# Setup of the transform tables reordered, first row transform handed over differently, and 14 matmuls of the tables repeated into an unread bank

### Which function is being tuned?

```python
# x: (4, 32, 256, 256) float32, alpha: scalar, w: (32, 64), weight: (32, 32, 5, 5)
def _frft_1d(x, a):                      # chirp-z form along the last axis, N = 256
    x = ifftshift(x); n = arange(N) - N // 2
    c1 = exp(-1j * PI * n**2 * tan(a * PI / 4) / N)
    c2 = exp(-1j * PI * n**2 / (N * sin(a * PI / 2)))
    y = ifft(fft(x * c1) * c2)
    return fftshift(y * c1 / sqrt(abs(sin(a * PI / 2)) + 1e-12))

# layer 0: group norm (16 groups), transform along both axes, |Y| and angle(Y)/PI, 1x1 mix, residual
Y = _frft2d(_gn(x).astype(complex64), alpha, alpha)
x = x + einsum('oc,bchw->bohw', w, concatenate([abs(Y), angle(Y) / PI], axis=1))
# layer 1: group norm, 5x5 convolution with reflected padding, residual
x = x + conv5x5_reflect(_gn(x), weight)
```

### What was edited?

In the setup on VectorE, independent small steps are no longer chained one by one by a semaphore, and the sine polynomial takes one fused instruction for each term. TensorE signals `setup_mm` after each of the three table products. ScalarE makes the two scaled copies of the first half of each product. VectorE works product by product (`turned`, `summed`) and scales set 0 of the statistics between them, and ScalarE rounds the high part of `Grow` (`rows_table_hi`). The statistics of channels 4 to 7 and the scaling of `mixw` come after `Grow` is ready; `sum1` of set 1 comes behind `first(0)`, and `mean1(1)` and `var1(1)` move into the loop. Between the table products and the wait for `Grow`, TensorE repeats one matmul of the tables 14 times into PSUM bank 7, which nobody reads. In the last stages `rows_out` on ScalarE comes ahead of `tall_hi`.

```diff
--- before.py
+++ after.py
@@ -124,7 +124,7 @@
         gn2 = sb("gn2", [P, 2, 16])
         wmax = sb("wmax", [P, 3])
 
-        names = """consts_in dft_in mats_in w_in setup_p setup_v setup_a setup_mm g_ready parts_done gcol_hi gcol_lo gcol_ready gfull_hi gfull_lo gfull_ready sum_ready mid_ready mid_in link
+        names = """consts_in dft_in mats_in w_in setup_p setup_v setup_a setup_mm g_ready gcol_hi gcol_lo gcol_ready gfull_hi gfull_lo gfull_ready sum_ready setup_t grow_hi mid_ready mid_in link
             st1_bn st1_v st1_p st1_read st1_a link1 norm_done fold_first fold_done raw_hi raw_lo
             s1_mm z_hi z_lo zmid_in0 zmid_in1 s2_mm odd_done y_free sq_done sum_done r_done d_done p_done rec_done q_done u_done sgn_done ang_done
             pol_out0 pol_out1 pol_out2 pol_out3 mix_mm x1_done st2_done
@@ -228,6 +228,9 @@
             return (part, *(Gcol[:, t, base + n:base + 3 * n].rearrange("p (i n) -> p i n", i=2) for t in range(2)))
 
         g_rows = [full.rearrange("p (i n) -> p i n", i=2) for full in (g_sum, parts[:, 2, :])]
+
+        def table_work(j):
+            return [part_tmp[:, 4 * j + n, :] for n in range(4)] + [parts[:, j, 0:256], parts[:, j, 256:512]]
 
         def minus_im(j):
             base, _, n = GCOL[j]
@@ -490,10 +493,22 @@
             act.wait_ge(S["setup_v"], 2)
             A.activation(grid[:, 1, :], grid[:, 1, :], ACT.Sin).then_inc(S["setup_a"], 1)
 
-            root_of_variance1(0)
+            act.wait_ge(S["setup_v"], 3)
+            for j in range(3):
+                act.wait_ge(S["setup_mm"], j + 1)
+                A.activation(part_tmp[:, 4 * j, :], psum[:, j, 0:256], ACT.Copy, scale=sc[:, 12 + j // 2:13 + j // 2])
+                A.activation(part_tmp[:, 4 * j + 1, :], psum[:, j, 0:256], ACT.Copy, scale=sc[:, 14 + j // 2:15 + j // 2])\
+                    .then_inc(S["setup_t"], 1)
+                if j == 1:
+                    root_of_variance1(0)
+
+            def rows_table_hi(j):
+                act.wait_ge(S["sum_ready"], j + 1)
+                A.activation(Grow[:, 0, j], g_rows[j], ACT.Copy, scale=ROW_SCALE / G_SCALE).then_inc(S["grow_hi"], 1)
+
+            rows_table_hi(0)
 
             def full_table_hi():
-                act.wait_ge(S["sum_ready"], 1)
                 for k, rows in enumerate(g_rows):
                     ins = A.copy(Gfull[:, 0, k, 1:3, :], rows)
                 ins.then_inc(S["gfull_hi"], 1)
@@ -617,6 +632,7 @@
 
             for n in range(FIRST, LAST + 2):
                 if n == 0:
+                    rows_table_hi(1)
                     full_table_hi()
                     full_table_minus()
                 if n == 4:
@@ -629,10 +645,10 @@
                     root_of_variance2(stat2_at(n, 2))
                 if channel(n - 2):
                     squares(n - 2)
+                if chunk_at(n, -2) is not None:
+                    rows_out(chunk_at(n, -2), 1)
                 if tall_at(n, 1) is not None:
                     tall_hi(tall_at(n, 1))
-                if chunk_at(n, -2) is not None:
-                    rows_out(chunk_at(n, -2), 1)
                 if channel(n - 4):
                     angle(n - 4)
                 if channel(n):
@@ -718,32 +734,30 @@
             link(V.tensor_scalar(a, sc[:, 0:1], float(np.float32(1e-4)), float(np.float32(2.0 - 1e-4)), ALU.max, ALU.min))
             y, z, acc = ang_s[:, 0, :], ang_s[:, 1, :], ang_s[:, 2, :]
             link(V.tensor_scalar(sc[:, 2:3], a, PI, None, ALU.mult))
-            link(V.tensor_scalar(y[:, 0:1], sc[:, 2:3], 0.5, None, ALU.mult))
+            V.tensor_scalar(y[:, 0:1], sc[:, 2:3], 0.5, None, ALU.mult)
             link(V.tensor_scalar(y[:, 1:2], sc[:, 2:3], 0.25, None, ALU.mult))
+            V.tensor_scalar(sc[:, 3:4], y[:, 0:1], -1.0, PI, ALU.mult, ALU.add)
             link(V.tensor_scalar(y[:, 2:3], y[:, 1:2], -1.0, HALF_PI, ALU.mult, ALU.add))
+            V.tensor_scalar(sc[:, 3:4], sc[:, 3:4], PI_LOW, None, ALU.add)
             link(V.tensor_scalar(y[:, 2:3], y[:, 2:3], HALF_PI_LOW, None, ALU.add))
-            link(V.tensor_scalar(sc[:, 3:4], y[:, 0:1], -1.0, PI, ALU.mult, ALU.add))
-            link(V.tensor_scalar(sc[:, 3:4], sc[:, 3:4], PI_LOW, None, ALU.add))
             link(V.tensor_tensor(y[:, 0:1], y[:, 0:1], sc[:, 3:4], ALU.min))
             link(V.tensor_tensor(z, y, y, ALU.mult))
             fact = [-1 / 6, 1 / 120, -1 / 5040, 1 / 362880, -1 / 39916800, 1 / 6227020800, -1 / 1307674368000]
-            link(V.tensor_scalar(acc, z, fact[6], fact[5], ALU.mult, ALU.add))
-            for f in fact[4::-1]:
-                link(V.tensor_tensor(acc, acc, z, ALU.mult))
-                link(V.tensor_scalar(acc, acc, f, None, ALU.add))
-            link(V.tensor_tensor(acc, acc, z, ALU.mult))
+            link(V.tensor_scalar(acc, z, fact[6], None, ALU.mult))
+            for f in fact[5::-1]:
+                link(V.scalar_tensor_tensor(acc, acc, f, z, ALU.add, ALU.mult))
             link(V.tensor_tensor(acc, acc, y, ALU.mult))
+            th, kk = grid[:, 0, :], grid[:, 1, :]
+            V.tensor_scalar(th, th, PI, None, ALU.mult)
             link(V.tensor_tensor(acc, acc, y, ALU.add))
+            V.tensor_scalar(sc[:, 6:7], acc[:, 0:1], float(W), None, ALU.mult)
+            V.tensor_scalar(sc[:, 8:9], acc[:, 0:1], 1e-12, None, ALU.add)
             link(V.reciprocal(sc[:, 4:5], acc[:, 2:3]))
+            V.reciprocal(sc[:, 7:8], sc[:, 6:7])
+            V.reciprocal(sc[:, 9:10], sc[:, 8:9])
             link(V.tensor_tensor(sc[:, 5:6], acc[:, 1:2], sc[:, 4:5], ALU.mult))
-            link(V.tensor_scalar(sc[:, 6:7], acc[:, 0:1], float(W), None, ALU.mult))
-            link(V.reciprocal(sc[:, 7:8], sc[:, 6:7]))
-            link(V.tensor_scalar(sc[:, 8:9], acc[:, 0:1], 1e-12, None, ALU.add))
-            link(V.reciprocal(sc[:, 9:10], sc[:, 8:9]))
-            th, kk = grid[:, 0, :], grid[:, 1, :]
-            link(V.tensor_scalar(th, th, PI, None, ALU.mult))
-            link(V.tensor_scalar(th[:, 0:2], th[:, 0:2], sc[:, 5:6], 1.0 / W, ALU.mult, ALU.mult))
-            link(V.tensor_scalar(th[:, 4:260], th[:, 4:260], sc[:, 5:6], 1.0 / W, ALU.mult, ALU.mult))
+            V.tensor_scalar(th[:, 0:2], th[:, 0:2], sc[:, 5:6], 1.0 / W, ALU.mult, ALU.mult)
+            V.tensor_scalar(th[:, 4:260], th[:, 4:260], sc[:, 5:6], 1.0 / W, ALU.mult, ALU.mult)
             link(V.tensor_scalar(th[:, 2:4], th[:, 2:4], sc[:, 7:8], None, ALU.mult))
             link(V.tensor_scalar(kk, th, float(1 / (2 * np.pi)), ROUND, ALU.mult, ALU.add))
             link(V.tensor_scalar(kk, kk, ROUND, None, ALU.subtract))
@@ -768,51 +782,47 @@
             for m in range(4):
                 channel_stats(m)
             spread1(0)
-            dve.wait_ge(S["setup_v"], 3)
+            rc, rs = cos_[:, 4:260], sin_[:, 4:260]
+            rows = g_rows
+
+            def turned(j):
+                t0, t1, ur, ui, gr, gi = table_work(j)
+                dve.wait_ge(S["setup_t"], j + 1)
+                V.scalar_tensor_tensor(ur, psum[:, j, 256:512], sc[:, 14 + j // 2:15 + j // 2], t0, ALU.mult, ALU.add)
+                link(V.scalar_tensor_tensor(ui, psum[:, j, 256:512], sc[:, 12 + j // 2:13 + j // 2], t1, ALU.mult, ALU.subtract))
+                V.tensor_tensor(gr, ur, rc, ALU.mult)
+                V.tensor_tensor(t1, ui, rs, ALU.mult)
+                V.tensor_tensor(gi, ui, rc, ALU.mult)
+                link(V.tensor_tensor(t0, ur, rs, ALU.mult))
+
+            def summed(j):
+                t0, t1, ur, ui, gr, gi = table_work(j)
+                V.tensor_tensor(gr, gr, t1, ALU.add)
+                return V.tensor_tensor(gi, gi, t0, ALU.subtract)
+
+            def rows_table_lo(j):
+                dve.wait_ge(S["grow_hi"], j + 1)
+                return V.scalar_tensor_tensor(Grow[:, 1, j], rows[j], ROW_SCALE / G_SCALE, Grow[:, 0, j], ALU.mult, ALU.subtract)
+
+            turned(0)
+            mean1(0)
+            turned(1)
+            summed(0)
+            link(summed(1))
+            var1(0)
+            V.tensor_tensor(g_sum, parts[:, 0, :], parts[:, 1, :], ALU.add).then_inc(S["sum_ready"], 1)
+            scale1(0)
+            turned(2)
+            summed(2).then_inc(S["sum_ready"], 1)
+            rows_table_lo(0)
+            rows_table_lo(1).then_inc(S["g_ready"], 1)
+            for m in range(4, 8):
+                channel_stats(m)
+            dve.wait_ge(S["link1"], LINKS1)
+            spread1(1)
             dve.wait_ge(S["mats_in"], 48)
             V.tensor_scalar(mixw[:, 0, :], mixw[:, 0, :], sc[:, 9:10], 1.0 / (ROW_SCALE * G_SCALE), ALU.mult, ALU.mult)
             link(V.tensor_scalar(mixw[:, 1, :], mixw[:, 1, :], -2.0 / float(np.pi), None, ALU.mult))
-            for m in range(4, 8):
-                channel_stats(m)
-            dve.wait_ge(S["setup_mm"], 1)
-            rc, rs = cos_[:, 4:260], sin_[:, 4:260]
```

(69 more changed lines are left out.)

### Where does the old version spend its time?

One profiled execution on the slowest core, in us unless ns is written; L12 is line 12 of the kernel. 1 busy time (PEld: TensorE's weight loads), 2 busy tenths in 40 slices (PEclk: granted clock), 3 DMA queues, 4 the chain that ended last, 5 costly groups with the idle time before them and its releaser, 6 DMA issues.

```text
span 1787.9 us, 24686 instructions
## 1 busy us (share of the span) xinstructions
PE 1674.3 (94%) x8209; PEld 847.5 (47%) x8209; DVE 1321.2 (74%) x1805; ACT 1277.2 (71%) x1755; POOL 1299.3 (73%) x1100
## 2 busy tenths in 40 slices
PE   2889999988998899999999999999999999998999
PEld 1334434444553455555555555555554544443444
DVE  7687878789888999777789999778789844443222
ACT  1488888877888899777778999777778972223431
POOL 1477777767777898878777889878777883335873
PEclk8999999999999999999999999999999999999999
DMA  4122223278764246777743346777632359973431
GB/s 135 43 78 100 89 89 106 84 271 290 268 222 137 94 141 231 247 250 261 273 135 124 124 137 243 257 262 255 232 111 85 117 186 336 353 256 113 140 128 65
DMA packets 224669, 315.85 MB, mean 177 GB/s; under 512 B 17648, under 2 KB 158496, under 8 KB 224544
## 3 DMA queue, kind: packets, MB, share of 16 engines
q1 hardware_dynamic: 224544, 314.28, 51.8%
HBM read 179.11 MB, written 134.74 MB: 176 GB/s over the span
## 4 chain that ended last, share of the span: by engine, by line
PE 68%; DVE 14%; ACT 10%; issue 6%; POOL 2%; DMA 0%; ACTq 0%; SPq 0%; POOLq 0%; DVEq 0%
PE psum L1143 22%; PE psum L1099 12%; PE psum L1088 12%; PE psum L1122 11%; PE psum L1167 7%; ACT L574 3%; ACT Z L549 2%; DVE trf L839 2%; DVE pol L862 2%; PE psum L1110 2%; DVE bst L674 1%; ACT pol L574 1%; DVE Z L833 1%; ACT sq L563 1%; ACT trf L575 1%
## 5 line engine op out<-in xcount | busy, mean ns | idle before, releaser
L1143 PE MATMUL psum<-conv_in,convw 128*128 128x512 f16 x2205 | 497.6, 381 | 11.2 <-DVE Gfull L885 7.2
L1099 PE MATMUL psum<-Grow,split 128*128 128x512 f16 x1536 | 365.5, 389 | 44.0 <-DVE Z L833 36.8
L1143 PEld LDWEIGHTS psum<-conv_in,convw 128*128 128x128 f16 x2205 | 213.1, 97 | 288.5 <-issue 38.4
L449 POOL TENSOR_TENSOR sq<-sq,pol 128x512 f32<-128x512 f32 x128 | 171.2, 1338 | 146.2 <-ACT sq L570 146.2
L1099 PEld LDWEIGHTS psum<-Grow,split 128*128 128x128 f16 x1536 | 150.6, 101 | 237.4 <-issue 71.8
L1122 PE MATMUL psum<-Gcol,Z 128*128 128x254 f16 (+1 forms) x2064 | 259.4, 273 | 0.2 <-issue 0.2
L1088 PE MATMUL psum<-arena,mixw 128*128 128x512 f32 x512 | 240.3, 597 | 12.0 <-issue 11.1
L833 DVE TENSOR_TENSOR Z<-psum,Z 128x1024 f16<-128x1024 f32 x128 | 156.1, 1220 | 124.7 <-ACT Z L549 124.6
L1110 PE MATMUL psum<-Gfull,Z 128*128 128x512 f16 x1008 | 225.8, 381 | 6.7 <-DVE trf L839 5.7
L1122 PEld LDWEIGHTS psum<-Gcol,Z 128*128 128x128 f16 x2064 | 201.4, 98 | 59.8 <-issue 28.0
L412 POOL TENSOR_TENSOR conv_in<-x1t,conv_in 128x520 f16<-128x520 f32 x147 | 198.7, 1380 | 30.1 <-ACT conv_in L587 30.1
(11 more groups left out here) (184 smaller groups left out, 2728.5 us busy)
## 6 DMA issues: line engine op xcount, KB each, us to landing
pol_dram<-pol SPq DMA_DIRECT2D x128, 512.0 KB, 2.9
arena<-pol_dram SPq DMA_DIRECT2D x128, 512.0 KB, 5.4
raw<-x SPq DMA_DIRECT2D x64, 512.0 KB, 4.1
arena<-x SPq DMA_DIRECT2D x128, 256.0 KB, 5.3
x_dram<-arena SPq DMA_DIRECT2D x256, 128.0 KB, 2.7
x1t<-x_dram SPq DMA_DIRECT2D x49, 640.0 KB, 4.9
out<-Gfull SPq DMA_DIRECT2D x196, 128.0 KB, 2.3
raw<-x_dram SPq DMA_DIRECT2D x10, 896.0 KB, 5.1
```

What stands on the lines that cost most here:

```text
L449: G.tensor_tensor(sq[:, m % 2, 0], sq[:, m % 2, 1], pol[:, m % 4, :, 0, :], ALU.add).then_inc(S["d_done"], 1)
L1099: ins = T.matmul(psum[:, f, :], split[:, k, xt, f, c, kb, :], Grow[:, gt, kb].rearrange("p i r -> p (i r)"), start=(kb, xt, gt) == terms[0 ...
L1143: ins = T.matmul(psum[:, 5 + n, :], convw[:, b % 2, wt, (0, 2, 1)[n], kx, :], conv_in[:, k % 2, xt, blocks, 4 - kx:4 - kx + W], start=(kx, ...
```

### What were the times without the change?

| | |
|---|---|
| time, median of 3 runs | 1790.62 us (1789.93 to 1791.49) |
| profiled execution, its own time | 1789.91 us |
| its span | 1787.9 us |
| PE (TensorE matmul) busy | 1674.3 us, 94% |
| VectorE (DVE) busy | 1321.2 us, 74% |
| ScalarE (ACT) busy | 1277.2 us, 71% |
| GpSimd (POOL) busy | 1299.3 us, 73% |
| chain that ended last | PE 68%, DVE 14%, ACT 10%, issue 6%, POOL 2% |
| mean granted TensorE clock | 0.982 |

### What was expected?

Bound taken: a serial VectorE chain until the first row transform at 47.14 us. 9.5 us of earlier start and 2.5 of clock, together 12.0, less some tenths for set 1 statistics, gave 1778.9 us, range 1776.0 to 1782.5.

### Did it help?

The edit saved 1.2% of the run time.

The kernel became faster by 21.4 us: 1769.66 us (1769.30 to 1770.79, 4 runs) against 1791.05 us (1789.93 to 1792.50, 4 runs), a ratio of 0.9881 with a 95% interval of 0.9864 to 0.9898.

The account below looks back on a forecast made before the run.

Parts of the forecast that it names:

- an earlier start of the first row transform: TensorE in the setup: the first row transform, before at 47.14 us, starts near 37.6 us, 9.5 us earlier.
- its clock: First row transform on TensorE: the repeats keep the clock up, 2.75 us instead of 5.30 at 0.50, returning 2.5 us.
- TensorE is nearly always busy: Behind the start of the first row transform TensorE hardly idles, so what the start gains should reach the end.
- nothing is tied to a fixed time: Behind the first row transform no work has a set time, so the start's gain should reach the end.
- Constants: Setup, before 18.01 us: fused polynomial and missing links save an estimated 2 us, so table products begin near 16 us.
- `Grow` complete at 34 to 36 us: Setup: turning and rounding finish then, allowing for additions stretched to about 1.4 us beside GpSimd.
- The bound by the 14 repeats: TensorE in the setup: 28 matmul instructions 0.43 us apart, 12.0 us in all, leave it free only near 37.6 us.
- perhaps 2 us of waiting: Setup, ahead of the first row transform: what the 14 repeats might cost while keeping the clock up.

### Why was the forecast wrong?

**The main cause that it missed.** The change took 21.4 us off, and about 9 of them come from two lines that the forecast gave no term: on ScalarE, near the end, `rows_out` (a finished convolution product out of PSUM) now comes ahead of `tall_hi` (the first rounded inputs of the tall convolution). Before, ScalarE waited 5.97 us for GpSimd's first tall rows while a finished product lay in PSUM, its copy standing behind that wait in ScalarE's program; VectorE's addition, and with it the PSUM bank that TensorE needed, came 6 us late, and the 30 matmuls behind the gap, at a granted clock of 0.68 on average from 1644 to 1654 us, took 2.9 us longer. With this order alone in the kernel before, the time fell from 1792.66 to 1782.84 us, a ratio of 0.9947 (0.9930 to 0.9964). With it alone taken back from the changed kernel, the time was 1779.11 us, ratio 0.9928 (0.9911 to 0.9945) in place of 0.9881. So without this order the change comes to the ratio that was forecast, 1778.9 / 1790.6 = 0.9935: the sum was a sum for the setup only. That it comes so near is partly luck, as the four times of that kernel spread from 1777.52 to 1783.47 us.

**The step that failed.** The forecast added up two gains, 9.5 us for an earlier start of the first row transform and 2.5 us for its clock, and set everything behind that start to nothing with the sentence that TensorE is nearly always busy there. The swapped order on ScalarE stood behind it without a term or a reason, and it measured 8.9 us in the traces (6.0 of idle TensorE and 2.9 of slower matmuls). The page before had the gap in plain sight, in its costliest group:

```profile
L1143 PE MATMUL psum<-conv_in,convw 128*128 128x512 f16 x2205 | 497.6, 381 | 11.2 <-DVE Gfull L885 7.2
```

Of 11.2 us of idle time ahead of the plain convolution matmuls, 7.2 us ended with VectorE's addition into the output rows, the operation that waits for `rows_out`, and 5.85 of these are the one gap. After the change the group of the same matmuls reads:

```profile
L1147 PE MATMUL psum<-conv_in,convw 128*128 128x512 f16 x2205 | 494.5, 379 | 5.4 <-POOL conv_in L415 3.1
```

The idle time falls by 5.8 us, another releaser now ends most of it, and 3.1 us of busy time are gone too, about what the lower clock cost behind the gap. A look at what this releaser waited for would have given the missing term.

**A second step, right only in part.** The forecast also said that nothing is tied to a fixed time, so that what the start gains should reach the end. In the trace of the changed kernel it did: the lead was 11.55 us at the second row transform and 11.45 us at 1607.68 us, where the last statistics are summed. In three other traces of the changed loop, with fewer repeats or the old ScalarE order, the lead shrank on the way, by 1.4 to 5.0 us; the table below has them.

**What was right.** For the setup the forecast was 12.0 us, and the trace of the changed kernel shows 11.45 to 11.55. The start of the first transform gained 9.2 us (forecast 9.5), its clock 2.55, and the wait behind it grew by 0.2 us.

- Constants: forecast 2 us less, measured 18.01 to 16.04.
- `Grow` complete at 34 to 36 us: measured 36.4, with one VectorE multiplication (L796) and one addition (L800) stretched to 1.38 and 1.26 us beside GpSimd. The Trainium skill ("SBUF — State Buffer", "SBUF: two separate sides") says that a VectorE operation with two SBUF inputs and a GpSimd operation that reads SBUF exclude each other: the one that starts first has the shared ports for its whole instruction. The trace agrees, as the same operations take 0.41 to 0.42 us alone, and these two ran beside two GpSimd subtractions that took 2.52 us together.
- The bound by the 14 repeats: forecast start of the first transform 37.6 us, measured 37.94, as 28 instructions 0.43 us apart. `Grow` had been complete for 1.5 us by then (forecast: perhaps 2 us of waiting).
- The clock: forecast 2.5 us, measured 5.30 - 2.75 = 2.55 us for the first transform.

**How much of it the repeats earn.** Most of the setup gain is the reordering. Without the repeats the column transform of channel 0 ended at 53.6 us, with 14 at 51.3 us, and before the change at 57.48 + 5.34 = 62.8 us: about 9.3 us from the reordered setup and 2.3 from the repeats. How the 9.3 divides among the parts of the reordering was not tested; the traces show only the 2.0 us of the constants apart. Further on the difference is larger. The traces of the kernels with the changed setup, with the lead over the kernel before in brackets:

| kernel | start of the third row transform | sum of `wmax` |
|---|---|---|
| before | 62.66 us | 1619.13 us |
| changed, 14 repeats | 51.10 us (11.56) | 1607.68 us (11.45) |
| changed, 10 repeats | 52.69 us (9.97) | 1610.56 us (8.57) |
| changed, no repeats | 53.39 us (9.27) | 1611.32 us (7.81) |
| changed, 14 repeats, old ScalarE order | 51.63 us (11.03) | 1613.05 us (6.08) |

The first three of the changed kernels differ at the `wmax` sum by 2.9 and 3.6 us, and the times of just these executions, 1769.38, 1772.33 and 1773.02 us, by 2.95 and 3.64. But each is one execution. Over all executions the times did not separate them: 1771.79 us without repeats, 1771.82 us with 10, 1769.66 us with 14, measured beside runs of the kernel before that themselves gave 1792.66, 1790.83 and 1791.05 us.

**What stays open.** Why the lead shrinks in some executions. In the last three rows TensorE waited 1.64 us in place of 0.44 us ahead of one column transform near 125 us, and 1.4 us were lost there. In the last row, which has the same setup as the changed kernel, more was lost later: the granted clock was 0.85 from 560 to 600 us in place of 0.91, a row transform near 980 us took 4.95 us in place of 4.44, and TensorE stood 1.89 and 1.75 us ahead of `mix` matmuls near 709 and 1106 us, where it stood 0.81 and 0.99 in the changed kernel. What set these off was not followed up.

### What carries over to other kernels?

Cost every hunk of a diff, also two swapped lines far from where the rest acts: ask which wait the moved instruction stood behind, and whether the idle row of the busiest engine names its product as the releaser. On an engine that works in program order, an instruction whose inputs are ready should not stand behind one that waits for another engine, above all at the seam between two stages, where the new stage's first inputs come late. And a gap on TensorE can cost more than its length, here 2.9 us on top of 6.0, when the matmuls behind it run at the lower clock. A gain at the start is not safe until the end either: with one and the same setup, 11.5 us of lead arrived in one execution and 6.1 in another.

### What did the runs show of the hardware?

**The clock under the same code differs from run to run.** Two kernels with the same setup and the same 14 repeats, the changed one and the one with only the later ScalarE order put back, had no idle time on TensorE from the table products to the end of the first transform. In the first, the second row transform ran at full clock (2.75 us). In the second, the timeline has:

```profile
24.68 12.26 PE L1186 MATMUL psum<-arena 128*128 128x512 f32 x28
36.78 2.75 PE L1103 MATMUL psum<-Grow,split 128*128 128x512 f16 x12
...
42.18 4.44 PE L1103 MATMUL psum<-Grow,split 128*128 128x512 f16 x12 [1.37 <-DVE Z L843]
```

The second transform took 4.44 us, although the idle times of TensorE between the two transforms were the same in both traces, 0.80 and 1.37 us. The first eight instructions of the table products, all starting behind an idle TensorE, took 6.16 us in the changed kernel, 5.46 us in this one, 6.10 us with 10 repeats and 6.56 us without. The Trainium skill ("TensorE: Matmul & The Clock Gate", Part 1) says that the hardware watches activity on a free-running basis, so that the same kernel shows different numbers of slow matmuls; these four traces agree. With 10 repeats the granted clock fell to 0.60 on average from 40 to 45 us, behind idle times of 1.83, 1.24 and 1.37 us. None of them was longer than the 2.45 us ahead of the second row transform of the kernel before, and within that idle time the clock rose: it was 0.50 from 50 to 52.5 us and 0.92 from 52.5 to 54.9, and the transform behind it took 2.75 us. So the length of the idle time just before does not tell the clock that follows. Whether the repeats make a fall less frequent, one trace of each kernel cannot show.
